# A windowed-attention and FP4 feed-forward layer: transposing loads moved to SyncE's queue, the causal mask moved into TensorE, a scratch tile moved from PSUM to SBUF

## The chip, the cores and the metric

The kernel runs on the 8 cores of one Trainium2 chip. The batch is split over the cores and no core talks to another. The time is device time in microseconds (us) of the slowest core, and less is better.

## What is computed

One pre-norm transformer layer on x of shape (32, 2048, 1024). The first half is attention with 16 heads of 64, in windows of 128 tokens: each window sees itself and the window in front of it, under a causal mask. The second half is a gated feed-forward net of width 2816 in which both inputs and all weights are rounded to a 4-bit grid, in blocks of 16 with one scale for each.

```python
def fp4_quant_dequant(x):                 # blocks of 16 along the last dim
    scale = max(abs(xb)) / 6.0            # at least 1e-12
    idx = jnp.searchsorted([0.25, 0.75, 1.25, 1.75, 2.5, 3.5, 5.0], abs(xb / scale))
    return [0, .5, 1, 1.5, 2, 3, 4, 6][idx] * sign(xb) * scale

# attention, per window of 128 queries and 256 keys
sim = einsum('bwid,bwjd->bwij', qw, kw) * 64 ** -0.5
sim = where(triu(ones((128, 256)), 129), -max, sim)       # causal
out = einsum('bwij,bwjd->bwid', softmax(sim), vw) @ wo + bo

# the layer
x = x + attention(layernorm(x))
x = x + fp4_linear(silu(fp4_linear(h, w_gate)) * fp4_linear(h, w_up), w_down)  # h = layernorm(x)
```

## The kernel before, in words

Each core has 4 sequences of 2048 tokens, cut into 16 chunks of 512 tokens (4 tiles of 128). The program is a list of instructions for each engine, written out by hand; each engine works its list strictly in order, and semaphores (one for each engine: sV for VectorE, sA for ScalarE, sP for TensorE; sG for POOL's stores, sL for SyncE's loads, sT for the transposing loads) make it wait. There are three stages with barriers between them.

**Weights.** All three feed-forward matrices are quantized in 52 jobs by VectorE (emit_quant) and written to DRAM.

**Attention,** 16 chunks. For each chunk: layernorm of four tiles, stored to DRAM (xn1s); eight transposing loads bring it back transposed (s2, L426 to L434); 24 projection groups of eight matmuls, emptied by ScalarE (make_projs, L478 to L516). Then four windows (emit_windows): for each of eight pairs of heads, TensorE computes the scores (mm_sim, four matmuls, L544), ScalarE the exponential (L570), VectorE multiplies the diagonal half by a 0/1 mask (v_mask, L581), TensorE multiplies by the values (mm_av, four matmuls, L601) and then computes the scores of the pair after next. Two PSUM score buffers and two SBUF buffers alternate. At the end of a window VectorE normalizes (L618, L622) and POOL stores. When all four are stored, eight transposing loads (s5, L645 to L652) bring the result back for the output projection (L671), and VectorE adds the residual (L690). The tail (emit_tail) then does the next chunk's first layernorm, and for each of four tiles the second layernorm and its quantization, with the next chunk's projections put between the tiles.

**Feed-forward,** 16 chunks. SyncE's list holds the residual loads l_x1 (L773 to L781: wait for the last VectorE result of the chunk before, then four loads). ScalarE's list holds l_xqt (L786 to L794: wait until the chunk before has finished its last up matmul, L787, then eight transposing loads of the quantized input) and, further on, l_hqt (L872 to L882). Each of the four tiles goes: gate matmuls (L806), silu on ScalarE (L818), up matmuls (L829), product on VectorE (v_h, L843), three quantizations of 1024, 1024 and 768 columns in place (emit_quant, L849), store to hqs by POOL. When all four tiles are stored, 22 transposing loads of hqs (l_hqt) feed 22 groups of eight matmuls (mm_dn, L891). A load waits for the matmul group two before it, as there are two SBUF buffers for it (L877), and for the load before it to have landed (L878). At the end four additions (v_res, L911), each of which waits for the store of the one before it (L909), and the next chunk's first gate group, which waits for the last addition and for l_xqt.

emit_quant on a tile: block maximum (L257), scale (L260), reciprocal (L263), absolute value into a scratch tile u (L265), u times reciprocal (L268), first comparison by one tensor_scalar (L270), three comparisons (L274), halving (L277), four comparisons (L281), sign (L286), scale (L290). Here u lies in PSUM (uoff) unless usb names a place in SBUF.

Of the kernel before, what the change touches and what calls it, by code (L numbers as in the profile page):

```python
# [9 lines left out]
BF16 = mybir.dt.bfloat16  # L10
# [34 lines left out]
F_XQ = 82944  # L45
NBF = 83968

# [46 lines left out]
def build_program(n_seq):  # L94
# [12 lines left out]
    wd_d = nc.dram_tensor("wdown", [DM, FI], F32, kind="ExternalInput").ap()  # L107
    mask_d = nc.dram_tensor("mask01", [W, W], BF16, kind="ExternalInput").ap()
    out_d = nc.dram_tensor("out", [n_tok, DM], F32, kind="ExternalOutput").ap()
    xn1s = nc.dram_tensor("xn1s", [CHUNK, DM], BF16).ap()  # L110
# [8 lines left out]
    with ExitStack() as es:  # L119
        bfar = es.enter_context(nc.sbuf_tensor("bfar", [128, NBF], BF16))  # L120
        far = es.enter_context(nc.sbuf_tensor("far", [128, NF32], F32))
        mask_sb = es.enter_context(nc.sbuf_tensor("mask_sb", [W, W], BF16))
        ones_c = es.enter_context(nc.sbuf_tensor("ones_c", [128, 1], BF16))
        ones_r = es.enter_context(nc.sbuf_tensor("ones_r", [1, 128], BF16))
# [172 lines left out]
        def p0_gp(e):  # L297
# [21 lines left out]
        p.on("gpsimd", p0_gp)  # L319
        sL.take(16)  # L320
        p.on("sync", lambda e: e.dma_start(out=mask_sb[:],
                                           in_=mask_d).then_inc(sL.h, 16))
        p.on("vector", lambda e: (e.memset(ones_c[:], 1.0),
# [97 lines left out]
        def emit_s2(cc):  # L421
            tpre1 = sT.n
            tw = sT.take(8 * 16)
            ce["tw"] = tw

            def s2(e, gq=ce["s2gq"], wg=ce["wo"], tpre1=tpre1):  # L426
                e.wait_ge(sG.h, gq)
                e.wait_ge(sP.h, wg)
                e.wait_ge(sT.h, tpre1)
                for k in range(8):  # L430
                    e.dma_start_transpose(
                        out=bfv(A_XNT + k * CHUNK, [[1, CHUNK]]),
                        in_=xn1s[:, k * 128:(k + 1) * 128]).then_inc(sT.h, 16)
            p.on("scalar", s2)  # L434
            return tw
# [87 lines left out]
        def emit_windows(cc):  # L523
            for w in range(WPC):
# [3 lines left out]
                def emit_sim(pp, w=w, norm_prev=norm_prev,  # L528
                             proj_done=ce["pdone"]):
                    pw = sP.take(1)  # L530
                    sim_incs[pp] = pw
                    guard = exp_bank_guard[pp % 2]

                    def mm_sim(e, p=pp, w=w, guard=guard,
                               norm_prev=norm_prev, proj_done=proj_done):
                        if p == 0:
                            e.wait_ge(sA.h, proj_done)
                        if guard:
                            e.wait_ge(sA.h, guard)
                        simc = PS_SIMA + (p % 2) * 1024  # L540
                        for j2 in range(2):
                            sub = j2 * 64
                            for j, sl in enumerate((w, w + 1)):
                                last = e.matmul(  # L544
                                    ps[:, simc + j2 * 512 + j * 128:
                                       simc + j2 * 512 + j * 128 + 128],
                                    bass.AP(bfar, sub * NBF + A_KT + p * 640
                                            + sl * 128,
                                            [[NBF, 64], [1, 128]]),
                                    bass.AP(bfar, sub * NBF + A_QT + p * 512  # L550
                                            + w * 128, [[NBF, 64], [1, 128]]),
                                    start=True, stop=True)
                        last.then_inc(sP.h, 1)
                    p.on("tensor", mm_sim)
# [3 lines left out]
                for p0 in range(8):  # L558
# [17 lines left out]
                    p.on("scalar", act_exp)  # L576
                    vwc = sV.take(1)

                    def v_mask(e, pt_off=pt_off, aw=aw):
                        e.wait_ge(sA.h, aw)  # L580
                        e.tensor_tensor(  # L581
                            out=bfv(pt_off + 128, [[256, 2], [1, 128]]),
                            in0=bfv(pt_off + 128, [[256, 2], [1, 128]]),
                            in1=bass.AP(mask_sb, 0,
                                        [[128, 128], [0, 2], [1, 128]]),
                            op=ALU.mult).then_inc(sV.h, 1)
                    p.on("vector", v_mask)
                    pw2 = sP.take(1)
                    pt_slot_guard[p0 % 2] = pw2

                    def mm_av(e, pt_off=pt_off, w=w, p=p0, vwc=vwc,
                              norm_prev=norm_prev):
                        e.wait_ge(sV.h, vwc)
                        if p == 0:
                            e.wait_ge(sV.h, norm_prev)
                        for j2 in range(2):
                            h = 2 * p + j2
                            for j, sl in enumerate((w, w + 1)):
                                lhsT = bfv(pt_off + j2 * 256 + j * 128,
                                           [[1, 128]])  # L600
                                last = e.matmul(  # L601
                                    ps[:, PS_AVS + h * 128:
                                       PS_AVS + h * 128 + 65],
                                    lhsT,
                                    bfv(A_VT + sl * 1040 + h * 65, [[1, 65]]),
                                    start=(j == 0), stop=(j == 1))
                        last.then_inc(sP.h, 1)
# [37 lines left out]
            def s5(e, gq=gq, tpre2=tpre2):  # L645
                e.wait_ge(sG.h, gq)
                e.wait_ge(sT.h, tpre2)
                for k in range(8):
                    e.dma_start_transpose(
                        out=bfv(A_XNT + k * CHUNK, [[1, CHUNK]]),  # L650
                        in_=aos[:, k * 128:(k + 1) * 128]).then_inc(sT.h, 16)
            p.on("scalar", s5)  # L652
            return tw2
# [95 lines left out]
        def p2_w(e):  # L749
# [8 lines left out]
            for cc in range(22):  # L758
                e.dma_start_transpose(
                    out=bfv(WDQ + cc * DM, [[1, DM]]),  # L760
                    in_=wdqs[:, cc * 128:(cc + 1) * 128]).then_inc(sT.h, 16)
        p.on("scalar", p2_w)
        barrier()
# [6 lines left out]
        for c in range(n_chunks):  # L770
# [15 lines left out]
            def l_xqt(e, c=c, pguard=up_last[0], tpre=tpre):  # L786
                e.wait_ge(sP.h, pguard)  # L787
                e.wait_ge(sT.h, tpre)
                for k in range(8):
# [3 lines left out]
                                k * 128:(k + 1) * 128]).then_inc(sT.h, 16)  # L793
            p.on("scalar", l_xqt)  # L794

            vh_inc = [vres2_last[0]]
            for t in range(TPC):
# [50 lines left out]
                for qoff, Fs in ((0, 1024), (1024, 1024), (2048, 768)):  # L848
# [3 lines left out]
                        bfv(F_H + qoff, [[16, Fs // 16], [1, 16]]),  # L852
                        Fs, uoff=PS_QU, nboff=qoff // 16)
                sG.take(16)
# [9 lines left out]
            hq_done = sG.n  # L864
            vlast = sV.n
            dn_pe = []
            for cc in range(22):
                sl = cc % 2
                guard = dn_pe[cc - 2] if cc >= 2 else None
                tw3 = sT.take(16)  # L870

                def l_hqt(e, cc=cc, sl=sl, guard=guard, hq_done=hq_done,  # L872
# [3 lines left out]
                    if guard is not None:  # L876
# [4 lines left out]
                        in_=hqs[:, cc * 128:(cc + 1) * 128]).then_inc(sT.h, 16)  # L881
                p.on("scalar", l_hqt)  # L882
                pq = sP.take(1)
# [51 lines left out]
def _mask01():  # L935
    jc = np.arange(W)[:, None]
    i = np.arange(W)[None, :]
    return (i >= jc).astype(ml_dtypes.bfloat16)

# [24 lines left out]
```

## Time and profile before

| | us |
|---|---|
| median of 2 runs | 10186.2 (10168.42 to 10203.97) |
| the profiled execution | 10234.45, span of its slowest core 10232.9 |
| cores 0 to 3, span | 10152.8 to 10232.9, mean granted TensorE clock 0.698 |
| cores 4 to 7, span | 10125.0 to 10151.3, clock 0.729 |

All rows are of core 3, the slowest. The profile gives, for each engine, the instructions with their start and duration, and for an idle time what ended it. DVE is VectorE, ACT ScalarE, PE TensorE's matmuls, PEld its weight loads, SP SyncE; a q behind the name (ACTq, SPq) is the engine's instruction queue, where the issuing of a DMA stands. The releaser behind an arrow is the event that came last before the instruction started.

### The profile page before, as it was taken

How to read it: one execution, taken by the hardware profiler on the slowest of the kernel's cores; microseconds unless marked ns; L12 is line 12 of the kernel's file. 1: busy time of each engine (PE TensorE's matmuls, PEld its weight loads, DVE VectorE, ACT ScalarE, POOL GpSimd, SP SyncE). 2: the span in 40 equal slices, each digit the busy share in tenths (PEclk: the TensorE clock that was granted, in tenths of full speed). 3: DMA queues.
4: the chain of work that ended last, by engine and by line, in shares of the span. 5: the costliest groups of instructions: out<-in, count | busy, mean ns of one | idle time of the engine just before them, and what ended most of it. 6: DMA issues, size and time to landing. Idle time of an engine off the chain costs nothing.

```text
span 10232.9 us, 60068 instructions; the slowest of 8 cores (10125.0 to 10232.9 us)
## 1 busy us (share of the span) xinstructions
PE 3956.0 (39%) x17280; PEld 1623.8 (16%) x17280; DVE 6000.2 (59%) x7333; ACT 1452.6 (14%) x2262; POOL 238.5 (2%) x445
## 2 busy tenths in 40 slices
PE   0000244455444444441444444444444434333433
PEld 0000111122211112110111111111111112111211
DVE  8999544555444455443675567456755675567555
ACT  0000132222322233220000000000000000000000
POOL 0000000000000000000000000000000000000000
PEclk9999966666666666565667666766667667776776
DMA  3111111111111111114001100110011001110110
GB/s 74 43 46 50 48 45 47 45 39 38 50 47 45 44 39 48 45 37 84 22 30 41 38 22 30 41 38 22 30 41 38 24 28 41 38 31 21 41 41 28
DMA packets 547445, 408.76 MB, mean 40 GB/s; under 512 B 479280, under 2 KB 479280, under 8 KB 546096
## 3 DMA queue, kind: packets, MB, share of 16 engines
q10 hardware_dynamic: 469184, 113.87, 5.6%
q0 software_dynamic: 51872, 189.30, 5.0%
q1 hardware_dynamic: 26064, 101.76, 3.3%
q8 instruction: 143, 2.34, 0.1%
q14 instruction: 182, 1.49, 0.1%
HBM read 118.53 MB, written 180.88 MB: 29 GB/s over the span
## 4 chain that ended last, share of the span: by engine, by line
DVE 49%; DMA 16%; PE 13%; issue 7%; DVEq 6%; ACTq 4%; ACT 4%; POOLq 0%; SPq 0%; PEldq 0%; POOL 0%
DVE bfar L281 10%; DVE bfar L274 10%; DMA bfar<-hqs 9%; DVE ps L265 3%; DVE ps L268 3%; DVE bfar L270 3%; DVE far L257 3%; PE ps L498 3%; PE ps L671 3%; DVEq L285 3%; DVE bfar L290 3%; DMA hqs<-bfar 2%; PE ps L829 2%; PE ps L806 2%; ACT bfar L570 2%
## 5 line engine op out<-in xcount | busy, mean ns | idle before, releaser
L498 PE MATMUL ps<-bfar 128*128 128x512 bf16 x3072 | 895.9, 467 | 2282.3 <-DMA bfar<-xn1s 1914.7
L281 DVE SCALAR_TENSOR_TENSOR bfar<-ps,bfar 128x1024 bf16<-128x1024 f32 (+2 forms) x1232 | 1500.4, 1218 | 96.3 <-issue 5.1
L829 PE MATMUL ps<-bfar 128*128 128x512 bf16 (+1 forms) x3072 | 811.3, 437 | 1340.9 <-ACT bfar L818 1340.9
L891 PE MATMUL ps<-bfar 128*128 128x512 bf16 x2816 | 739.3, 411 | 1233.9 <-DMA bfar<-hqs 1233.7
L274 DVE SCALAR_TENSOR_TENSOR bfar<-ps,bfar 128x1024 bf16<-128x1024 f32 (+2 forms) x924 | 1125.5, 1218 | 72.3 <-issue 3.9
L806 PE MATMUL ps<-bfar 128*128 128x512 bf16 (+1 forms) x3072 | 795.1, 431 | 706.0 <-DVE far L911 268.9
L911 DVE TENSOR_TENSOR far<-far,ps 128x1024 f32<-128x1024 f32 x64 | 78.1, 1221 | 1294.7 <-PE ps L891 1094.1
L498 PEld LDWEIGHTS ps<-bfar 128*128 128x128 bf16 x3072 | 348.6, 115 | 2829.0 <-issue 2754.0
L250 ACT ACTIVATE bfar<-bfar 128x1024 bf16<-128x1024 bf16 (+1 forms) x192 | 189.2, 985 | 3273.2 <-DVE bfar L290 2148.2
L843 DVE TENSOR_TENSOR bfar<-ps,bfar 128x2816 bf16<-128x2816 f32 x64 | 197.8, 3091 | 770.8 <-PE ps L829 569.6
L829 PEld LDWEIGHTS ps<-bfar 128*128 128x128 bf16 x3072 | 344.1, 114 | 1807.9 <-issue 1686.3
L891 PEld LDWEIGHTS ps<-bfar 128*128 128x128 bf16 x2816 | 267.6, 103 | 1704.0 <-issue 1545.5
L806 PEld LDWEIGHTS ps<-bfar 128*128 128x128 bf16 x3072 | 341.0, 112 | 1161.9 <-issue 1030.0
L671 PE MATMUL ps<-bfar 128*128 128x512 bf16 x1024 | 329.0, 493 | 344.0 <-DMA bfar<-aos 272.9
L690 DVE TENSOR_TENSOR far<-far,ps 128x1024 f32<-128x1024 f32 x64 | 78.1, 1221 | 627.4 <-PE ps L678 627.4
L818 ACT ACTIVATE bfar<-ps 128x512 bf16<-128x512 f32 (+1 forms) x384 | 179.9, 572 | 1680.1 <-PE ps L806 1680.1
L570 ACT ACTIVATE bfar<-ps,cneg,ceighth 128x512 bf16<-128x512 f32 x512 | 371.8, 774 | 265.8 <-PE ps L544 262.8
L290 DVE TENSOR_TENSOR bfar<-bfar,far 128x1024 bf16<-128x1024 bf16 (+2 forms) x308 | 375.3, 1218 | 45.8 <-DMA wgqs<-bfar 21.9
L268 DVE TENSOR_TENSOR ps<-ps,far 128x1024 f32<-128x1024 f32 (+2 forms) x308 | 377.6, 1226 | 24.0 <-issue 1.3
L581 DVE TENSOR_TENSOR bfar<-bfar,mask_sb 128x256 bf16<-128x256 bf16 x512 | 147.4, 291 | 414.7 <-ACT bfar L570 409.7
L270 DVE TENSOR_SCALAR bfar<-ps 128x1024 bf16<-128x1024 f32 (+2 forms) x308 | 375.0, 1217 | 24.9 <-issue 1.7
L601 PE MATMUL ps<-bfar 128*128 128x65 bf16 x2048 | 195.0, 236 | 333.8 <-DVE bfar L581 333.8
(67 smaller groups left out, 3301.6 us busy)
## 6 DMA issues: line engine op xcount, KB each, us to landing
hqs<-bfar POOLq DMA_DIRECT2D x64, 704.0 KB, 3.4
far<-x SPq DMA_DIRECT2D x64, 512.0 KB, 6.5
x1s<-far POOLq DMA_DIRECT2D x64, 512.0 KB, 3.0
far<-x1s SPq DMA_DIRECT2D x64, 512.0 KB, 7.3
out<-far POOLq DMA_DIRECT2D x64, 512.0 KB, 3.5
xn1s<-bfar POOLq DMA_DIRECT2D x64, 256.0 KB, 2.3
aos<-bfar POOLq DMA_DIRECT2D x64, 256.0 KB, 2.4
xqs<-bfar POOLq DMA_DIRECT2D x64, 256.0 KB, 2.4
```

Source lines behind the costliest of these rows:

```text
L257: e.tensor_reduce(out=am3, in_=xf3, axis=AX.X, op=ALU.max, apply_absolute_value=True)
L268: e.tensor_tensor(out=u3, in0=u3, in1=rc_b, op=ALU.mult)
L270: e.tensor_scalar(out=g, in0=u, scalar1=0.25, scalar2=None, op0=ALU.is_gt)
L274: e.scalar_tensor_tensor(out=g, in0=u, scalar=t, in1=g, op0=ALU.is_gt, op1=ALU.add)
L281: e.scalar_tensor_tensor(out=g, in0=u, scalar=t, in1=g, op0=ALU.is_gt, op1=ALU.add)
L290: e.tensor_tensor(out=q3, in0=g3, in1=sc_b, op=ALU.mult).then_inc(sV.h, 1)
L498: last = e.matmul(ps[:, col:col + 512], lhs_fn(k), rhs_fn(k), start=(k == 0), stop=(k == 7))
L570: e.activation(out=bfv(pt_off, [[1, 512]]), in_=bass.AP(ps, simc, [[4096, 128], [512, 2], [1, 256]]), func=AF.Exp, bias=cneg3[:], scale=ce ...
L671: e.matmul(ps[:, PS_WO + half * 512: PS_WO + half * 512 + 512], bfv(A_XNT + k * CHUNK + t * 128, [[1, 128]]), bfv(A_WO + k * DM + half * 5 ...
L806: last = e.matmul(ps[:, ns:ns + nw], bfv(F_XQT + k * CHUNK + t * 128, [[1, 128]]), bfv(WGQ + k * FI + ns, [[1, nw]]), start=(k == 0), stop ...
L829: last = e.matmul(ps[:, ns:ns + nw], bfv(F_XQT + k * CHUNK + t * 128, [[1, 128]]), bfv(WUQ + k * FI + ns, [[1, nw]]), start=(k == 0), stop ...
L891: last = e.matmul(ps[:, PS_DN + t * DM + half * 512: PS_DN + t * DM + half * 512 + 512], bfv(F_HQT + sl * 512 + t * 128, [[1, 128]]), bfv( ...
```

## The change

Five things change.

1. All transposing loads go from ScalarE's list to SyncE's: s2, s5, the weights' loads (p2_w), l_xqt and l_hqt. Each stands in SyncE's list at the place at which it stood in the program, so l_xqt of a chunk comes behind that chunk's l_x1.
2. The mask is added to the scores in TensorE: it now holds 0 and -30000, and one matmul of an identity matrix with it, in each half of the score buffer, accumulates onto the diagonal scores. VectorE's v_mask goes, and mm_av waits for ScalarE's exponential directly. The identity is one more small load at the start.
3. In the feed-forward quantization the scratch tile u lies in SBUF, in fp32, in place of PSUM.
4. The 22 loads of hqs rotate over four SBUF buffers in place of two, and wait for the matmul group four before them. The wait for the load before (L878) stays.
5. The first mm_dn waits for the last v_h in place of the last quantization.

```diff
@@ -43,7 +43,7 @@
 F_XQ = 82944
-NBF = 83968
+NBF = 84992
 
@@ -317,9 +319,11 @@
         p.on("gpsimd", p0_gp)
-        sL.take(16)
-        p.on("sync", lambda e: e.dma_start(out=mask_sb[:],
-                                           in_=mask_d).then_inc(sL.h, 16))
+        sL.take(32)
+        p.on("sync", lambda e: (e.dma_start(out=mask_sb[:],
+                                            in_=mask_d).then_inc(sL.h, 16),
+                                e.dma_start(out=ident_sb[:],
+                                            in_=ident_d).then_inc(sL.h, 16)))
         p.on("vector", lambda e: (e.memset(ones_c[:], 1.0),
@@ -431,7 +435,7 @@
                         in_=xn1s[:, k * 128:(k + 1) * 128]).then_inc(sT.h, 16)
-            p.on("scalar", s2)
+            p.on("sync", s2)
             return tw
@@ -541,7 +545,7 @@
                             for j, sl in enumerate((w, w + 1)):
-                                last = e.matmul(
+                                e.matmul(
                                     ps[:, simc + j2 * 512 + j * 128:
@@ -549,7 +553,12 @@
                                             + w * 128, [[NBF, 64], [1, 128]]),
-                                    start=True, stop=True)
+                                    start=True, stop=(j == 0))
+                            last = e.matmul(
+                                ps[:, simc + j2 * 512 + 128:
+                                   simc + j2 * 512 + 256],
+                                ident_sb[:], mask_sb[:],
+                                start=False, stop=True)
                         last.then_inc(sP.h, 1)
@@ -574,23 +583,12 @@
                     p.on("scalar", act_exp)
-                    vwc = sV.take(1)
-
-                    def v_mask(e, pt_off=pt_off, aw=aw):
-                        e.wait_ge(sA.h, aw)
-                        e.tensor_tensor(
-                            out=bfv(pt_off + 128, [[256, 2], [1, 128]]),
-                            in0=bfv(pt_off + 128, [[256, 2], [1, 128]]),
-                            in1=bass.AP(mask_sb, 0,
-                                        [[128, 128], [0, 2], [1, 128]]),
-                            op=ALU.mult).then_inc(sV.h, 1)
-                    p.on("vector", v_mask)
                     pw2 = sP.take(1)
                     pt_slot_guard[p0 % 2] = pw2
 
-                    def mm_av(e, pt_off=pt_off, w=w, p=p0, vwc=vwc,
+                    def mm_av(e, pt_off=pt_off, w=w, p=p0, aw=aw,
                               norm_prev=norm_prev):
-                        e.wait_ge(sV.h, vwc)
+                        e.wait_ge(sA.h, aw)
                         if p == 0:
@@ -649,7 +647,7 @@
                         in_=aos[:, k * 128:(k + 1) * 128]).then_inc(sT.h, 16)
-            p.on("scalar", s5)
+            p.on("sync", s5)
             return tw2
@@ -759,7 +757,7 @@
                     in_=wdqs[:, cc * 128:(cc + 1) * 128]).then_inc(sT.h, 16)
-        p.on("scalar", p2_w)
+        p.on("sync", p2_w)
         barrier()
@@ -791,7 +789,7 @@
                                 k * 128:(k + 1) * 128]).then_inc(sT.h, 16)
-            p.on("scalar", l_xqt)
+            p.on("sync", l_xqt)
 
@@ -850,7 +848,7 @@
                         bfv(F_H + qoff, [[16, Fs // 16], [1, 16]]),
-                        Fs, uoff=PS_QU, nboff=qoff // 16)
+                        Fs, usb=X_SB + 4096 + 2048, nboff=qoff // 16)
                 sG.take(16)
@@ -862,11 +860,11 @@
             hq_done = sG.n
-            vlast = sV.n
+            vlast = vh_inc[0]
             dn_pe = []
             for cc in range(22):
-                sl = cc % 2
-                guard = dn_pe[cc - 2] if cc >= 2 else None
+                sl = cc % 4
+                guard = dn_pe[cc - 4] if cc >= 4 else None
                 tw3 = sT.take(16)
@@ -879,7 +877,7 @@
                         in_=hqs[:, cc * 128:(cc + 1) * 128]).then_inc(sT.h, 16)
-                p.on("scalar", l_hqt)
+                p.on("sync", l_hqt)
                 pq = sP.take(1)
@@ -935,7 +933,11 @@
     i = np.arange(W)[None, :]
-    return (i >= jc).astype(ml_dtypes.bfloat16)
+    return np.where(i >= jc, 0.0, -30000.0).astype(ml_dtypes.bfloat16)
+
+
+def _ident():
+    return np.eye(W, dtype=ml_dtypes.bfloat16)
 
```

## Rows read from the trace of the kernel before

**Rows 1.** The page: its head, and the chain that ended last, by engine.
```profile
span 10232.9 us, 60068 instructions; the slowest of 8 cores (10125.0 to 10232.9 us)
...
DVE 49%; DMA 16%; PE 13%; issue 7%; DVEq 6%; ACTq 4%; ACT 4%; POOLq 0%; SPq 0%; PEldq 0%; POOL 0%
```

**Rows 2.** Windows, attention and feed-forward: stretch, length, busy time of each engine.
```profile
1262.00:4541.00 3279.00, 1536.07 (x8052) 642.20 (x8052) 1612.68 (x3127) 978.64 (x1563) 130.96 (x243) 0.62 0.14 43
...
4785.00:10233.00 5448.00, 2345.70 (x8960) 952.75 (x8960) 3234.23 (x3200) 365.92 (x577) 68.03 (x128) 0.68 0.11 33
```

**Rows 3.** Timeline around one feed-forward chunk's end: start, duration, engine, line, idle before.
```profile
5121.97 10.44 ACTq L790 DMA_TRANSPOSE bfar<-xqs  x8
...
5140.36 1.22 DVE L911 TENSOR_TENSOR far<-far,ps 128x1024 f32<-128x1024 f32 x1 [3.62 <-DMA out<-far]
5141.67 1.74 SPq L776 DMA_DIRECT2D far<-x1s  x4
...
5141.73 13.23 PE L806 MATMUL ps<-bfar 128*128 128x512 bf16 x48 [17.43 <-DVE far L911]
```

**Rows 4.** Waits of SyncE's queue: total us, times, longest.
```profile
SPq L774 <- DVE far L911: 5071.9, 15, 354.5
```

**Rows 5.** Timeline: chunk 0 of the feed-forward, and a later issue of residual loads.
```profile
4785.32 12.32 ACTq L790 DMA_TRANSPOSE bfar<-xqs  x8
...
4799.65 11.98 PE L806 MATMUL ps<-bfar 128*128 128x512 bf16 x48 [214.22 <-DMA bfar<-xqs]
...
5480.74 3.23 SPq L776 DMA_DIRECT2D far<-x1s  x4
```

**Rows 6.** Timeline of one attention chunk around s2.
```profile
2459.26 0.54 POOL L414 DMA_DIRECT2D xn1s<-bfar  x1 [6.26 <-DVE bfar L222]
...
2462.44 10.15 ACTq L431 DMA_TRANSPOSE bfar<-xn1s  x8
...
2475.57 18.62 PE L498 MATMUL ps<-bfar 128*128 128x512 bf16 x64 [47.56 <-DMA bfar<-xn1s]
```

**Rows 7.** DMA issues of the whole span: count, KB each, median us to landing.
```profile
xn1s<-bfar POOLq DMA_DIRECT2D x64, 256.0 KB, 2.3
```

**Rows 8.** Instructions by line and shape: count, busy us, mean ns, idle before.
```profile
L270 DVE TENSOR_SCALAR bfar<-ps 128x1024 bf16<-128x1024 f32 x236 | 289.0, 1224 | 19.1 <-issue 1.3
...
L286 DVE TENSOR_TENSOR bfar<-bfar 128x1024 bf16<-128x1024 bf16 x236 | 163.5, 693 | 18.0 <-issue 0.4
...
L265 DVE SCALAR_TENSOR_TENSOR ps<-far 128x1024 f32<-128x1024 f32 x108 | 133.2, 1233 | 8.1
...
L270 DVE TENSOR_SCALAR bfar<-ps 128x768 bf16<-128x768 f32 x64 | 61.3, 957 | 5.2 <-issue 0.4
...
L222 DVE TENSOR_SCALAR bfar<-far 128x1024 bf16<-128x1024 f32 x64 | 52.0, 813 | 5.1
```

**Rows 9.** The chain that ended last, where a down projection starts: start, duration, what.
```profile
5060.06 2.56 DMA bfar<-hqs
...
5062.75 3.58 PE ps L891 x8
...
5066.46 2.66 DMA bfar<-hqs
```

**Rows 10.** The chain that ended last, inside one attention window.
```profile
2574.21 0.79 ACT bfar L570
...
2575.53 0.38 PE ps L601 x4
...
2576.40 0.79 ACT bfar L570
```

**Rows 11.** Timeline: score matmuls of two pairs at once, and of one.
```profile
2571.09 0.61 PE L544 MATMUL ps<-bfar 64*128 64x128 bf16 x8
...
2573.65 0.40 PE L544 MATMUL ps<-bfar 64*128 64x128 bf16 x4
```

## What the change will do to the time, and why

> **What bounds the kernel now.** I read the page first. The chain that ended last lies on VectorE for half of the span, on DMA for 16% and on TensorE for 13% [rows 1]: no engine is busy throughout, and the time is a sum of steps that wait for each other. Then busy time by stage, since the change touches two stages in different ways [rows 2]. Attention takes 3279 us with TensorE busy for 1536 and VectorE for 1613; feed-forward takes 5448 us with VectorE busy for 3234. Both are chains of hand-overs, so I cost each edit only where it lies on the chain.
>
> The timeline around the end of a feed-forward chunk shows the chain to watch [rows 3]. Every stretch there has one engine at work: eight transposing loads of the next chunk's input are issued by ScalarE from 5121.97 for 10.44 us, while the additions and their stores run; the fourth addition ends at 5140.36 + 1.22 = 5141.58, and the next chunk's first gate matmul starts 0.15 us later, at 5141.73. The loads had long landed. Then come gate, silu, up, and VectorE's quantizations.
>
> **Part 1a: l_xqt behind l_x1.** In SyncE's list l_xqt now stands behind l_x1, and l_x1 waits for the last addition of the chunk before. SyncE waits for exactly that, 15 times [rows 4]. So the eight loads that were hidden can be issued only when the additions are over, and the gate matmuls wait for them. In the new order: 0.09 us from the addition to the first residual load (5141.67); four residual loads are issued in 1.74 us [rows 3], once in 3.23 [rows 5]; then eight transposing loads, from first issue to first matmul. Such a set took 13.13 us when it ran alone (2475.57 - 2462.44) [rows 6], and 14.33 us at the start of the feed-forward stage, where the residual loads were issued at the same moment (4799.65 - 4785.32) [rows 5]. With 1.8 and 13.6 the gate starts 0.09 + 1.8 + 13.6 = 15.5 us after the addition in place of 0.15: +15.3 us. From 0.09 + 1.74 + 13.13 to 0.09 + 3.23 + 14.33 that is +14.8 to +17.5. Nothing covers it: TensorE, ScalarE and VectorE all need the gate. 15 chunks give +230 us, and chunk 0, whose loads already ran into its gate, +2 for the residual issues: +232 (224 to 265).
>
> **Part 1b: s2, s5, l_hqt.** These keep their place on the chain. s5 and l_hqt wait for POOL's stores on a ScalarE that has nothing else to do, so the same wait moves to SyncE at no gain. The x loads that SyncE issues in attention wait for the end of the tail before, which VectorE passes before it can do any of the four windows that s5 waits for; so they delay neither. s2 gains a little. Its condition is the last xn1 store, issued at 2459.26 and landing 2.3 us later, 2461.56 [rows 6, 7]; ScalarE came to it only at 2462.44, behind a square, a sum and a root. With 0.1 us for the wait that is -0.8 us for 15 chunks, -12 (0 to -15). ScalarE is free 10 us earlier after s2, but its next work that others wait for is the emptying of the projections, which wait for the loads themselves.
>
> What an issue costs on SyncE no row shows. ScalarE is occupied for 10.44 / 8 = 1.3 us by each transposing load [rows 3]. SyncE's plain loads take 1.74 / 4 = 0.44 each; POOL's 0.54. I take no difference. About 728 of these loads now lie one behind the other on the chain (352 hqs, and 8 each in 16 s2, 16 s5, 15 l_xqt), so each 0.1 us of difference would be 73 us; this is the widest unknown. The Trainium skill (DMA: Bandwidth & Descriptors, SWDGE vs HWDGE vs iDMA) says that a DMA issued from ScalarE goes by the same hardware path as one from SyncE; by it the sum stays as it is, and no run here shows it yet.
>
> **Part 2: the mask in TensorE.** In a window the chain goes exponential, mask, values, next scores, next exponential [rows 10]. From the end of an exponential (2574.21 + 0.79 = 2575.00) to the values matmul (2575.53) are 0.53 us, with VectorE between. A direct hand-over to TensorE takes 0.15 us where VectorE gives it (5141.58 to 5141.73, above); I take that for ScalarE's too. So each such hop gets 0.38 shorter; three lie on a window's chain, and a fourth, behind the normalization, loses the mask's own 0.30: -1.44 us. Against it three of the window's score steps carry two more matmuls each, with a weight load of the identity. From below: eight score matmuls take 0.61 us and four 0.40 [rows 11], 0.05 for one more. From above: four values matmuls, of 65 columns and with full weight loads, take 0.38 [rows 10], under 0.1 each, and 128 columns may take half as much again: 0.15. I take 0.1 each, as the columns are those of the lower row and the weight loads those of the upper: +0.2 a step, +0.6 in a window. 64 windows times (-1.44 + 0.6) = -54 us (-73 to -35). VectorE's own freed time is worth nothing, as it waited there.
>
> **Part 3: u in SBUF.** Feed-forward quantization is on the chain throughout, so each microsecond of VectorE counts there. The only instruction with one tensor input and u as that input is L270: 1.224 us for 1024 columns and 0.957 for 768, from PSUM [rows 8]. The nearest row that reads fp32 from SBUF and writes bf16 is L222 with 0.813, though it also takes two scalars from memory. A two-columns-a-cycle instruction without them is L286, 0.693. A tile has two of 1024 and one of 768: 2 x (1.224 - 0.693) + 0.4 = 1.46 us, or 2 x 0.411 + 0.3 = 1.13 by L222. Over 64 tiles -93 to -72; I take -90, near L286's end, as the constants of L270 are immediates and L222's come from memory. The Trainium skill (VectorE: DVE Perf Modes, The perf-mode tier table) states two elements a cycle for an fp32 tensor_scalar in SBUF and at most one for fp32 from PSUM; L222 at 0.813 for 1024 columns, against 1.224, agrees. L265, L268, L274 and L281 take two tensors and stay at 1.2 us.
>
> **Parts 4 and 5: four buffers, earlier down start.** The third load of hqs waited for the first, cold matmul group (5062.75 + 3.58 = 5066.33, issue at 5066.46) [rows 9]. Without that it goes 2 x 2.67 us after 5060.06, at 5065.4: -1.1 us per chunk, once, since eight warm matmuls (13.23 / 48 = 0.28 each [rows 3], 2.2 us) are shorter than a load (2.66), and L878 still puts the loads in single file. 16 chunks: -18 (-20 to 0). Part 5 gives nothing: the first down matmul waits for a load that waits for the store that waits for the quantization.
>
> **The sum.** +232 - 12 - 54 - 90 - 18 = +58 us. The profiled execution took 10234.45 us, so it would be 10292 by its own clock; it stands 48 us above the median of the runs shown, to which I carry the difference: 10186.2 + 58 = 10244 us.
>
> **The rivals.**
> *SyncE issues a transposing load slower.* Then 728 steps pay for it. It decides (over 2%, 204 us) from (204 - 58) / 728 = 0.20 us each, with 0.3 us each 10244 + 218 = 10462. Nothing in the profile speaks for it but that no such load was ever issued there. Chance 0.07.
> *SyncE issues it faster.* Its plain loads at 0.44 leave room. It takes (204 + 58) / 728 = 0.36 us each to be faster by over 2%; 0.4 each gives 9953. Against it: in the single file of hqs loads it is the landing, 2.56 to 2.66 us from the start of the issue [rows 9], that sets the beat. Chance 0.05.
> *L270 keeps its time, or the added matmuls eat the mask's gain.* +90 or +54: 10334 or 10298; both: 10388, just short of 2%. L222 speaks against the first. Chance 0.09.
> *The loads stay hidden.* It would need SyncE to reach l_xqt before the additions end, against rows 4 and the list: 10244 - 230 = 10014. Chance 0.03.
> *Two-input instructions on an SBUF u change pace.* Slower: seven of them in each quantization at half rate would cost 7 x 2816 / 0.96 ns = 20.5 us a tile, 1314 us in all: 11558. L265 with two fp32 SBUF sources took 1.233 us, the same as from PSUM [rows 8]. Faster: half the time would give some 9590. Chance 0.01 each. The Trainium skill (Vector Engine (DVE) Microarchitecture Reference, Points that are easy to get wrong) states that halving for two sources in SBUF that are not bf16; L265 disagrees.
>
> **How the numbers follow.** The forecast of +58 has the remaining 0.74, and its own range is 10200 to 10330 (terms at their bounds: 224 - 15 - 73 - 93 - 20 = +23, and 265 - 35 - 72 = +158, widened below by a few hundredths of a microsecond per load). To hold 8 in 10 it takes in the third rival's single misses: 10165 to 10350. Two percent, 204 us, is about what a measurement of this kernel can tell from no change. Faster by more: 0.06; slower by more: 0.08; within: 0.86.
>
> **What would show it.** Right: TensorE idle some 33 us before each first gate group, released by a load of xqs and not by L911; SyncE's transposing loads starting 2 us after the last addition; L270 at about 0.7 us in feed-forward and unchanged elsewhere; two exponentials of a window 2.0 us apart in place of 2576.40 - 2574.21 = 2.19; third hqs load on the 2.7 us beat; attention about 65 us shorter and feed-forward about 125 longer. Wrong: an issue on SyncE far from 1.3 us, L274 or L281 off 1.22 us, or a gate that starts behind L911 as before.

## The result, and the profile after

The changed kernel takes 10385.5 us (median), the kernel before beside it 10203.7; the ratio is 1.019, with a 95% interval of 1.016 to 1.022. The forecast was 1.006 (+58 us); by the ratio the kernel got 196 us slower (the medians differ by 182), beyond the upper end of the range. Two parts did what was forecast, and one went the other way: the mask in TensorE, forecast as a gain of 54 us, is a loss of 109 to 126 us.

The spans of the two profiled executions differ by 10441.2 - 10232.9 = 208 us. Where they come from is read from the first and the last transposing load of a kind; 15 chunk periods lie between them. First the changed kernel, the lines' summary rows (least, median and longest ns, first and last start):

```profile
L647 SPq DMA_TRANSPOSE bfar<-aos x128: 1122/1261/1272, 1315.1 to 4643.8; - x128
L877 SPq DMA_TRANSPOSE bfar<-hqs x352: 1122/1123/1138, 5143.3 to 10415.6; - x176
```

and the kernel before:

```profile
L649 ACTq DMA_TRANSPOSE bfar<-aos x128: 1122/1262/1630, 1307.2 to 4555.5; - x128
L879 ACTq DMA_TRANSPOSE bfar<-hqs x352: 1122/1124/1128, 5060.1 to 10207.3; - x176
```

From first to last, attention went from 3248.3 us to 3328.7 (+80) and feed-forward from 5147.2 to 5272.3 (+125). The forecast had attention 65 us shorter and feed-forward 125 longer. So the miss lies in attention. That feed-forward came out to the microsecond is luck: the rows are of one core in each kernel and cover 15 of the 16 chunks. The same rows of the other cores give 3195 to 3251 us for attention and 5096 to 5176 for feed-forward in the kernel before; averaged over the eight cores the two stretches grew by 92 and by 131 us. A second thing stands in these rows: a transposing load occupies SyncE exactly as long as it did ScalarE, 1.12 us at least and 1.26 in a row.

In feed-forward the gate waits for the loads of xqs, as forecast. SyncE and TensorE at the end of a chunk, timeline of the changed kernel:

```profile
5143.32 59.16 SPq L877 DMA_TRANSPOSE bfar<-hqs  x22
5222.44 1.77 SPq L774 DMA_DIRECT2D far<-x1s  x4
5224.36 13.07 SPq L788 DMA_TRANSPOSE bfar<-xqs  x8
...
5239.08 13.25 PE L804 MATMUL ps<-bfar 128*128 128x512 bf16 x48 [32.67 <-DMA bfar<-xqs]
```

This answers [rows 3]: the eight loads started at 5121.97 while the additions ran, and the gate 0.15 us after the last addition. Now the residual loads take 1.77 us, and from the first load of xqs to the gate are 5239.08 - 5224.36 = 14.72 us. From SyncE's wake-up to the gate that is 16.6 us, against the 15.4 of the forecast's steps (0.09 before it left out). Issuing the eight took 13.07 us right behind the residual loads, against 10.44 in the kernel before. The wait in front of the gate over all chunks:

```profile
PE ps L804 <- DMA bfar<-xqs: 713.0, 16, 211.2
```

and in the kernel before:

```profile
PE ps L806 <- DVE far L911: 268.9, 15, 18.8
```

Without chunk 0 that is (713.0 - 211.2) / 15 = 33.5 us, where it was 268.9 / 15 = 17.9: 15.5 us more for each chunk.

In attention a window went from 9.80 to 11.77 us. The start of the normalization marks it; VectorE's timeline of the changed kernel:

```profile
2609.33 0.26 DVE L616 RECIPROCAL far<-ps 128x16 f32<-128x16 f32 x1 [10.21 <-PE ps L599]
...
2621.10 0.26 DVE L616 RECIPROCAL far<-ps 128x16 f32<-128x16 f32 x1 [10.21 <-PE ps L599]
```

and of the kernel before:

```profile
2581.13 0.26 DVE L618 RECIPROCAL far<-ps 128x16 f32<-128x16 f32 x1 [0.70 <-PE ps L601]
...
2590.93 0.26 DVE L618 RECIPROCAL far<-ps 128x16 f32<-128x16 f32 x1 [0.70 <-PE ps L601]
```

64 windows by 1.97 us are 126 us. (Some windows are a little longer: over all windows of each trace the mean went from 9.87 to 11.81 us, 124 us in all.) The chain that ended last shows what fills the window now, in the changed kernel (L548 scores, L557 mask, L599 values):

```profile
2600.59 0.33 PE ps L548 x2
2600.91 0.22 PE ps L557
2601.13 0.22 PE ps L599 x4
2601.35 0.33 PE ps L548 x2
2601.68 0.22 PE ps L557
2601.90 0.33 PE ps L548 x2
2602.22 0.22 PE ps L557
2602.45 0.22 PE ps L599 x4
```

It stays on TensorE without a gap. A step is 2 x (0.33 + 0.22) + 0.22 = 1.32 us. The exponential (0.79) and the hand-overs have dropped out of the chain: with two buffers in turn they now lie beside TensorE's work. TensorE is busy for 32.5 of 35 us here (first row), and for 21.2 of 41 before (second row); both at a granted clock of 0.50, the level of 1.2 GHz:

```profile
2597.00:2632.00 35.00, 32.47 (x240) 16.98 (x240) 4.46 (x6) 18.48 (x24) 1.62 (x3) 0.50 0.08 30
```

```profile
2562.00:2603.00 41.00, 21.18 (x248) 12.07 (x248) 15.82 (x41) 21.73 (x30) 2.26 (x5) 0.50 0.25 78
```

### The profile page after: what moved, and what is told of

The parts are those of the page before. It is cut to its first block, busy times and chain, and to the rows that moved or that the text cites. A ratio compares the mean times of both kernels' runs of the same rounds, so it can differ in the third digit from the quotient of the medians.

```text
span 10441.2 us, 61061 instructions; the slowest of 8 cores (10357.1 to 10441.2 us)
## 1 busy us (share of the span) xinstructions
PE 4396.5 (42%) x18304; PEld 1811.2 (17%) x18304; DVE 5762.9 (55%) x6821; ACT 1476.7 (14%) x2262; POOL 238.5 (2%) x445
## 4 chain that ended last, share of the span: by engine, by line
DVE 47%; PE 17%; DMA 16%; DVEq 6%; issue 6%; SPq 6%; ACT 2%; ACTq 0%; POOLq 0%; PEldq 0%; POOL 0%
DVE bfar L283 10%; DVE bfar L276 10%; DMA bfar<-hqs 9%; DVE far L259 3%; DVEq L287 3%; PE ps L669 3%; PE ps L548 3%; DVE bfar L292 3%; PE ps L502 3%; DVE bfar L272 2%; DVE far L270 2%; DVE far L267 2%; PE ps L827 2%; PE ps L557 2%; DMA hqs<-bfar 2%
## 5 line engine op out<-in xcount | busy, mean ns | idle before, releaser
L502 PE MATMUL ps<-bfar 128*128 128x512 bf16 x3072 | 902.8, 469 | 2251.2 <-DMA bfar<-xn1s 1894.7
L827 PE MATMUL ps<-bfar 128*128 128x512 bf16 (+1 forms) x3072 | 820.2, 441 | 1266.8 <-ACT bfar L816 1266.8
L889 PE MATMUL ps<-bfar 128*128 128x512 bf16 x2816 | 789.3, 434 | 1125.8 <-DMA bfar<-hqs 1125.6
L804 PE MATMUL ps<-bfar 128*128 128x512 bf16 (+1 forms) x3072 | 827.9, 445 | 914.2 <-DMA bfar<-xqs 713.0
L283 DVE SCALAR_TENSOR_TENSOR bfar<-far,bfar 128x1024 bf16<-128x1024 f32 (+1 forms) x768 | 872.7, 1136 | 60.2 <-issue 3.4
L502 PEld LDWEIGHTS ps<-bfar 128*128 128x128 bf16 x3072 | 349.4, 115 | 2804.0 <-issue 2770.5
L276 DVE SCALAR_TENSOR_TENSOR bfar<-far,bfar 128x1024 bf16<-128x1024 f32 (+1 forms) x576 | 654.5, 1136 | 45.0 <-issue 2.6
L827 PEld LDWEIGHTS ps<-bfar 128*128 128x128 bf16 x3072 | 347.0, 114 | 1740.3 <-issue 1662.2
L283 DVE SCALAR_TENSOR_TENSOR bfar<-ps,bfar 128x1024 bf16<-128x1024 f32 (+1 forms) x464 | 628.1, 1354 | 36.2 <-issue 1.7
L804 PEld LDWEIGHTS ps<-bfar 128*128 128x128 bf16 x3072 | 348.9, 115 | 1395.3 <-issue 1337.0
L889 PEld LDWEIGHTS ps<-bfar 128*128 128x128 bf16 x2816 | 279.4, 106 | 1633.5 <-issue 1576.0
L276 DVE SCALAR_TENSOR_TENSOR bfar<-ps,bfar 128x1024 bf16<-128x1024 f32 (+1 forms) x348 | 471.1, 1354 | 27.1 <-issue 1.3
L669 PE MATMUL ps<-bfar 128*128 128x512 bf16 x1024 | 330.6, 495 | 337.6 <-DMA bfar<-aos 266.5
L579 ACT ACTIVATE bfar<-ps,cneg,ceighth 128x512 bf16<-128x512 f32 x512 | 396.1, 777 | 357.4 <-PE ps L557 350.1
L548 PE MATMUL ps<-bfar 64*128 64x128 bf16 x2048 | 395.9, 294 | 15.3 <-ACT bfar L518 15.3
```

The lines of the kernel that those rows point to most:

```text
L276: e.scalar_tensor_tensor(out=g, in0=u, scalar=t, in1=g, op0=ALU.is_gt, op1=ALU.add)
L283: e.scalar_tensor_tensor(out=g, in0=u, scalar=t, in1=g, op0=ALU.is_gt, op1=ALU.add)
L502: last = e.matmul(ps[:, col:col + 512], lhs_fn(k), rhs_fn(k), start=(k == 0), stop=(k == 7))
L548: e.matmul(ps[:, simc + j2 * 512 + j * 128: simc + j2 * 512 + j * 128 + 128], bass.AP(bfar, sub * NBF + A_KT + p * 640 + sl * 128, [[NBF, ...
L579: e.activation(out=bfv(pt_off, [[1, 512]]), in_=bass.AP(ps, simc, [[4096, 128], [512, 2], [1, 256]]), func=AF.Exp, bias=cneg3[:], scale=ce ...
L669: e.matmul(ps[:, PS_WO + half * 512: PS_WO + half * 512 + 512], bfv(A_XNT + k * CHUNK + t * 128, [[1, 128]]), bfv(A_WO + k * DM + half * 5 ...
```

## The experiments

The ratios below are to the kernel before, run beside each on the same chip.

**The mask back on VectorE.** The changed kernel without part 2: no mask matmul, and v_mask is in VectorE's list again.

```diff
-                            last = e.matmul(
-                                ps[:, simc + j2 * 512 + 128:
-                                   simc + j2 * 512 + 256],
-                                ident_sb[:], mask_sb[:],
-                                start=False, stop=True)
...
-                        e.wait_ge(sA.h, aw)
+                        e.wait_ge(sV.h, vwc)
```

> The changed kernel with part 2 alone undone: VectorE multiplies by the 0/1 mask again, no mask matmul. Theory A (the mask matmuls made TensorE the bound of the windows: a window takes 11.77 us in the changed kernel's trace against 9.80 before): windows return to 9.8 us, 64 x 1.97 = 126 us come back, ratio to before 1.0192 - 0.0123 = 1.007. Rival theory B (windows got slower because SyncE issues the loads or because u lies in SBUF): windows stay near 11.8 us and the ratio near 1.019.

Measured 1.0085 (1.006 to 1.011), 10288.6 us: 0.0107 of the time, 109 us, came back, and the difference of the intervals holds the 126 of the windows. VectorE's timeline has the windows at 9.80 us again:

```profile
2549.49 0.26 DVE L622 RECIPROCAL far<-ps 128x16 f32<-128x16 f32 x1 [0.70 <-PE ps L605]
...
2559.30 0.26 DVE L622 RECIPROCAL far<-ps 128x16 f32<-128x16 f32 x1 [0.70 <-PE ps L605]
```

The loads on SyncE and u in SBUF are still there, so theory B falls.

**l_xqt in front of l_x1.** The two blocks change places in SyncE's list.

```diff
+            p.on("sync", l_xqt)
             p.on("sync", l_x1)
-            p.on("sync", l_xqt)
```

> The changed kernel with l_xqt put in front of l_x1 in SyncE's list, nothing else. If the queue's order is what exposes the eight loads of xqs: TensorE's idle time before the first gate group falls from 33 us to about 18, with L909's addition as releaser, 15 x 15.3 + 2 = 232 us less, ratio 1.0192 - 0.0227 = 0.9965. If instead these loads are slow on SyncE's queue for another reason, or collide with the stores of the result, less than half of that.

Measured 0.9977 (0.9952 to 1.0003), 10191.3 us: 0.0215 less than the changed kernel, 219 us. The addition releases the gate again in 15 chunks, and the loads of xqs only in the first:

```profile
PE ps L804 <- DVE far L909: 260.5, 15, 20.3
PE ps L804 <- DMA bfar<-xqs: 210.5, 1, 210.5
```

The wait before the gate is 17.4 us again, 16.1 less a chunk. The order in the queue was the cause. The eight loads were issued in 10.7 to 11.5 us there, so that they are slow on SyncE for another reason falls.

**Both.** The edits of the two runs above together.

> Both of the above at once. What is left of the change are the other loads on SyncE, u in SBUF and four buffers. If the two losses are independent they add: 126 + 232 = 358 us less than the changed kernel, ratio 0.984, about 10042 us. From the terms left: 64 x 1.46 = 93 us for u, 16 x 1.7 = 27 for the hqs loads, some 40 in attention: 160 us under before, the same. If they hide each other, ratio 0.99 or more.

Measured 0.9836 (0.9795 to 0.9877), 10040.1 us. The two losses add up within the noise (0.0107 + 0.0215, against 0.0356 for both together): they sit in different stages.

**u in SBUF alone,** on the kernel before.

```diff
-                        Fs, uoff=PS_QU, nboff=qoff // 16)
+                        Fs, usb=X_SB + 4096 + 2048, nboff=qoff // 16)
```

> The kernel before with part 3 alone: u in SBUF in the feed-forward quantization. L270 falls from 1.224 to 0.693 us and from 0.957 to 0.56: 64 x 1.46 = 93 us less, plus 0.008 us for each of 384 instructions that wrote PSUM (3 us): ratio 0.9906. Rival: VectorE's two-column mode holds up POOL's descriptor writing or something else on the chain, and less than half arrives: ratio above 0.995.

Measured 0.9891 (0.9855 to 0.9927), 10106.6 us: -111 us, with 93 inside the interval. The rows of this run, by line and shape:

```profile
L268 DVE TENSOR_TENSOR far<-far 128x1024 f32<-128x1024 f32 x128 | 156.9, 1226 | 9.9 <-issue 0.4
L265 DVE SCALAR_TENSOR_TENSOR far<-bfar 128x1024 f32<-128x1024 bf16 x128 | 156.8, 1225 | 9.9 <-issue 0.4
...
L270 DVE TENSOR_SCALAR bfar<-far 128x1024 bf16<-128x1024 f32 x128 | 88.8, 694 | 10.2 <-issue 0.4
...
L270 DVE TENSOR_SCALAR bfar<-far 128x768 bf16<-128x768 f32 x64 | 35.8, 559 | 5.3 <-issue 0.4
```

L270 takes 0.694 us in place of 1.224 [rows 8], and the two instructions that now write u to SBUF, L268 with both inputs in fp32 SBUF, stay at 1.226.

**Where the mask matmuls stand.** Three runs on the question why two matmuls cost so much. In the first both stand behind all four scores:

```diff
-                            last = e.matmul(
+                        for j2 in range(2):
+                            last = e.matmul(
                                 ps[:, simc + j2 * 512 + 128:
                                    simc + j2 * 512 + 256],
                                 ident_sb[:], mask_sb[:],
                                 start=False, stop=True)
```

> The changed kernel with both mask matmuls behind all four score matmuls, in place of one behind each half; same work, same result. Theory R (row halves): score matmuls of the two halves use different rows of the array and overlap (four took 0.35 us before); a full-height mask matmul between them ends that, so a step takes 2 x 0.33 + 2 x 0.22 = 1.10 us. With the masks last it takes 0.35 + 0.44 = 0.8, so a window falls from 11.77 to about 9.8 us (the exponentials become the limit) and the time by 120 us, ratio 1.007. Theory P (a mask matmul waits for the score it accumulates onto): the second mask still follows its score, the first one no longer: a gain of at most 0.1 us a step, 8 x 0.1 x 64 = 51 us, ratio 1.014. Theory C (six matmuls simply cost 1.1 us at this clock): no change.

Measured 1.0046 (1.0029 to 1.0064), 10255.3 us. The same matmuls in another order take 0.0146 of the time less, 149 us. A window takes 9.48 us, below the 9.80 of the kernel before:

```profile
2537.31 0.26 DVE L617 RECIPROCAL far<-ps 128x16 f32<-128x16 f32 x1 [7.92 <-PE ps L600]
...
2546.79 0.26 DVE L617 RECIPROCAL far<-ps 128x16 f32<-128x16 f32 x1 [7.92 <-PE ps L600]
```

The chain inside a window of this run (L548 scores, L558 mask, L580 exponential, L600 values):

```profile
2540.21 0.79 ACT bfar L580
...
2541.13 0.38 PE ps L600 x4
2541.51 0.33 PE ps L548 x4
2541.84 0.34 PE ps L558 x2
...
2542.32 0.79 ACT bfar L580
...
2543.24 0.38 PE ps L600 x4
```

Four scores take 0.33 us together, what two took between the masks. The chain runs through ScalarE again.

The second keeps the order of the changed kernel, but the mask matmuls write to unused columns, so the kernel leaves out the causal mask:

```diff
-                                ps[:, simc + j2 * 512 + 128:
-                                   simc + j2 * 512 + 256],
+                                ps[:, simc + j2 * 512 + 256:
+                                   simc + j2 * 512 + 384],
                                 ident_sb[:], mask_sb[:],
-                                start=False, stop=True)
+                                start=True, stop=True)
```

> The changed kernel with the mask matmuls in the same places and of the same size, but each writes to 128 unused PSUM columns of its bank and accumulates onto nothing; the causal mask is thereby left out. Theory R: windows stay at 11.77 us, as the rows of the array are what is held. Theory P: each mask matmul gets cheaper by the wait, windows under 10.5 us.

One execution: 10405.3 us, and windows as in the changed kernel, 11.77 us:

```profile
2612.10 0.26 DVE L616 RECIPROCAL far<-ps 128x16 f32<-128x16 f32 x1 [10.21 <-PE ps L599]
...
2623.87 0.26 DVE L616 RECIPROCAL far<-ps 128x16 f32<-128x16 f32 x1 [10.21 <-PE ps L599]
```

The windows take the same time without accumulation, and theory P falls.

The third keeps order and accumulation, and gives each mask matmul half the height, on the rows of its scores (half of the mask is left out):

```diff
-                                ident_sb[:], mask_sb[:],
+                                bass.AP(ident_sb, sub * 128,
+                                        [[128, 64], [1, 128]]),
+                                bass.AP(mask_sb, sub * 128,
+                                        [[128, 64], [1, 128]]),
                                 start=False, stop=True)
```

> The changed kernel with mask matmuls of half height: 64 rows of the identity and of the mask, on the same rows of the array as the scores of their half (half of the mask is thereby left out). They still accumulate onto the scores. Theory R: the halves overlap again and a step takes about 0.5 us; a window falls to some 9.0 us, bound by exponential, hand-over, values, scores. Theory P: no change, 11.8 us.

One execution: 10247.0 us. The six matmuls of a step take 0.47 us in place of 1.10:

```profile
2542.06 0.38 PE ps L602 x4
2542.44 0.34 PE ps L548 x4
2542.77 0.13 PE ps L557 x2
```

and a window 8.76:

```profile
2529.69 0.26 DVE L619 RECIPROCAL far<-ps 128x16 f32<-128x16 f32 x1 [7.20 <-PE ps L602]
...
2538.45 0.26 DVE L619 RECIPROCAL far<-ps 128x16 f32<-128x16 f32 x1 [7.20 <-PE ps L602]
```

Number, order and accumulation are those of the changed kernel; only the height differs. Theory C falls too, and theory R is what is left of the three.

**Four loads of hqs in flight.** On both undone, each buffer gets a semaphore of its own and the wait for the load before goes.

```diff
-                    e.wait_ge(sT.h, tw3 - 16)
+                    if cc == 0:
+                        e.wait_ge(sT.h, sT_now)
...
-                        in_=hqs[:, cc * 128:(cc + 1) * 128]).then_inc(sT.h, 16)
+                        in_=hqs[:, cc * 128:(cc + 1) * 128]
+                    ).then_inc(sH[sl].h, 16)
```

> On top of both undone (l_xqt in front, mask on VectorE): each of the four hqs buffers gets a semaphore of its own and the wait for the load before goes, so up to four transposing loads are in flight. The single file of 22 loads at 2.67 us (about 59 us) should turn into TensorE's pace, 22 x 2.0 to 2.3 us plus 5 us at the start, 50 to 53 us: 7 to 9 us a chunk, 110 to 145 us in all, ratio about 0.972. If loads in flight slow each other to 2.6 us each, no gain over both undone (0.984).

Measured 0.9609 (0.9576 to 0.9642), 9804.5 us: 0.0227 below both undone, 232 us, more than the 110 to 145 expected. The timeline shows why:

```profile
4988.14 37.13 SPq L889 DMA_TRANSPOSE bfar<-hqs  x22
```

```profile
4991.06 39.93 PE L902 MATMUL ps<-bfar 128*128 128x512 bf16 x176 [63.77 <-DMA bfar<-hqs]
```

TensorE runs all 176 matmuls without a gap, 0.227 us each, at a granted clock of 0.95. I had taken 2.0 to 2.3 us for eight from groups with a wait before each, some at a lower granted clock; in one piece eight take 1.82. From the first load to the last matmul are 42.9 us here, where 50 to 53 were expected. (Five of the 16 chunks take 46 to 51 us; the granted clock of the four longest is 0.78 to 0.79.) Part 4 of the change had bought the four buffers for this and left the wait in place that kept all but one load from being in flight.

**All that helped, together.** The edits of e2 (l_xqt in front), e5 (masks last) and e8 (four in flight) on the changed kernel.

> The version that the runs so far point to: the changed kernel with l_xqt in front of l_x1, both mask matmuls behind all four score matmuls, and four hqs loads in flight on four semaphores. From the trace of e5 a window takes 9.53 us with the masks last and 9.87 with the mask on VectorE, so against e8 (ratio 0.9609) 64 x 0.34 = 22 us less: ratio 0.959, about 9780 us. Rival: the gain of the masks in e5 came with something else, and the ratio stays at 0.961 or above; 0.002 is within the interval of three rounds, so the trace's window decides.

Measured 0.9596 (0.9552 to 0.964), 9762.4 us. Against e8's 0.9609 the ratio can't tell them apart, so the 22 us are not shown by the times; the trace has the shorter window, 9.48 us (the 9.53 and 9.87 of the expectation are means over a whole trace):

```profile
2550.63 0.26 DVE L618 RECIPROCAL far<-ps 128x16 f32<-128x16 f32 x1 [7.92 <-PE ps L601]
...
2560.11 0.26 DVE L618 RECIPROCAL far<-ps 128x16 f32<-128x16 f32 x1 [7.92 <-PE ps L601]
```

It is 6% faster than the changed kernel (0.9596 / 1.0192) and 4% faster than the one before.

**The loads alone,** on the kernel before, l_xqt in front.

```diff
-            p.on("scalar", s2)
+            p.on("sync", s2)
...
-            p.on("scalar", l_hqt)
+            p.on("sync", l_hqt)
```

> The kernel before with the transposing loads on SyncE's list, l_xqt in front of l_x1, and nothing else of the change. The terms seen in traces: s2 starts 0.74 us earlier, a set of eight lands 0.35 us sooner in s2 and in s5, and 22 hqs loads take some 0.5 us less: 16 x 1.9 = 31 us, ratio 0.997. Rival: attention outside the windows got 2.9 us a chunk shorter in e1's trace, of which these terms explain 1.4; if the queue is the cause of all, 16 x 3.4 = 54 us, ratio 0.9947. Second rival: nothing, 1.000.

Measured 0.9992 (0.9971 to 1.0012): between -30 and +12 us. The 31 us expected lie at the interval's edge, the second rival (no difference) lies inside it, and the rival of 54 us falls. The queue change by itself is worth next to nothing.

## Why the prediction was wrong

Step by step, in its order.

**l_xqt behind l_x1: right.** Forecast +232 (224 to 265); e2 gives 219 by the ratios, and the wait in front of the gate 15 x 16.1 = 242 against e2 or 15 x 15.5 = 233 against the kernel before. The mechanism, the place and the fact that nothing covers it held, and so did the bounds of the whole step: from the last addition's end (5221.14 + 1.22) to the gate are 16.72 us, 16.6 more than the 0.15 of before. The set of eight by itself took 14.72 us in this chunk, 0.4 above the upper of its two rows (14.33, with the residual loads beside it), so the upper row would have been the better choice than the middle.

**The other loads: right in size, and the widest unknown was none.** An issue costs the same on both engines. The forecast of -12 us lies inside e10's -30 to +12. In e10's trace the stretch of attention is 20 us shorter than before in the mean of the eight cores (3192 against 3212).

**The mask: the step that failed, in sign and size.** The prediction put "0.1 each, 0.2 for two" for the added matmuls, with 0.3 for two as the upper bound. In the changed kernel a step of scores takes 1.10 us, and four scores alone 0.33 (e5): the two mask matmuls cost 0.77 us, 0.38 each. Even with the masks in their best place, behind all scores, the two take 0.34 us (e5), above the upper bound of 0.3; the window gets 0.32 us shorter there, about 20 us in all, and not 54. The half that was right is the hand-over: from exponential to values are 2541.13 - (2540.21 + 0.79) = 0.13 us in e5's chain (0.15 was taken), in place of 0.53.

What failed first is how the bounds were made. They came from the spacing of matmuls that were all alike: one more score matmul among scores [rows 11], one more values matmul among values. In e5's trace the four scores of a step start at 2541.442, 2541.449, 2541.523 and 2541.530; where the pair of one half stands alone, in the changed kernel, its two start at 2601.286 and 2601.368, 0.082 us apart. So the four are two such pairs, one 0.007 us behind the other: the upper and the lower half of the array work at once. A full-height matmul between the halves parts them. TensorE's timeline of the changed kernel shows what each passage costs, from start to start:

```profile
2601.29 0.39 PE L548 MATMUL ps<-bfar 64*128 64x128 bf16 x2
2601.61 0.29 PE L557 MATMUL ps<-mask_sb,ident_sb 128*128 128x128 bf16 x1
2601.83 0.39 PE L548 MATMUL ps<-bfar 64*128 64x128 bf16 x2
2602.16 0.29 PE L557 MATMUL ps<-mask_sb,ident_sb 128*128 128x128 bf16 x1
2602.24 0.43 PE L599 MATMUL ps<-bfar 128*128 128x65 bf16 x4
```

From a mask to half-height scores are 0.22 us, from the last score to a mask 0.24 (2601.611 - 2601.368), but from a mask to the values, of full height too, only 0.08. So the height of the neighbour counts, and not the mask's own work: each change of height takes 0.18 (from the last values to the scores, 2601.286 - 2601.107) to 0.24 us, and the changed kernel has four in a step where e5, e7 and the kernel before have two. By the chain's rows the same comes out as 2 x 0.33 in place of 0.33 for the scores and 0.22 for each mask: 0.33 + 0.44 = 0.77, the whole added time. That it is the height that does it is shown by e7, where only the height of the mask matmuls differs (with it half of the mask is left out); that the order decides is shown by e5. Why a change of height costs this much, by the load of the weights or by the matmul behind it, no run separates. The Trainium skill (TensorE: Matmul & The Clock Gate, The mechanism) says that a weight load overlaps a running matmul only when the two use different row groups. e6 and e7 would fit, with 0.22 us for each mask with all rows, wherever it writes, and 0.13 us for two with half of them. e8 speaks against it as a general rule: its 176 full-height matmuls have a weight load of 0.10 us each and still start 0.227 us apart without a gap, so the loads ran beside matmuls on the same rows.

What failed second is the model of the window. The sum added each step's extra time to the old chain. With 1.10 us of scores and 0.22 of values for each pair, TensorE's own work is 1.32 us a pair, where the old loop took 2576.40 - 2574.21 = 2.19 for two pairs, 1.10 each [rows 10]. TensorE is the bound from there: two pairs take 2 x 1.32 = 2.6 us, where the forecast had 2.0, and the chain no longer passes through the exponentials at all. The gain of 1.44 us a window on hand-overs was then worth nothing: 8 x 1.32 = 10.6 us of TensorE, and the rest at the window's ends, make 11.77. The rival "the added matmuls eat the mask's gain" was priced at no more than +54, since it only let the gain go to zero; an engine that becomes the bound had no price of its own. The range had a slip besides: its upper end of 10330 lies below the 10186 + 158 = 10344 of its own terms. The measured time lies above either.

**u in SBUF: right.** -93 by the trace's durations (0.694 and 0.559 us), -111 (-148 to -74) by the run, -90 forecast.

**Four buffers: right in kind.** The chain of the changed kernel, where a down projection starts, answers [rows 9]:

```profile
5143.32 2.62 DMA bfar<-hqs
...
5149.14 3.29 DMA bfar<-hqs
```

The third load starts 5.82 us after the first, 6.40 before; no matmul stands between them on the chain any more. The forecast had 1.1 us a chunk, and this chunk shows 0.6 (its second load started 0.35 us late for a reason that the profile doesn't name). Over all 16 chunks the way from the first load to the last matmul went from 63.8 to 62.2 us in the mean, on the slowest core of each trace; that is 1.7 a chunk or 27 us, where 18 were forecast. No run has parts 4 and 5 alone, so this is read and not tested. What more loads in flight can give, 232 us in e8, lay behind the wait that stayed.

**The sum.** With the mask at +126, in place of -54, the steps give 58 + 180 = 238 us; the runs have 196 (165 to 227), and the traces 208. With the +109 that e1's times give for the mask it is 58 + 163 = 221, inside the interval, so these runs show nothing that is left over. For attention the account closes by the traces too: 15 x 4 x 1.97 = 118 us for the windows less the 20 of e10's loads make 98, and the mean of the eight cores grew by 92.

## What to carry to other kernels

Before adding a matmul to a burst of small ones, look at which rows of the array its neighbours use: a full-height one between half-height ones cost here their overlap and two more changes of height, and moving it behind the burst gave 149 us for the same work. When work moves to another engine, add up that engine's whole work in the loop and compare it with the loop's time first; savings on hand-overs count only while the chain still passes through them. And in a queue that is worked in order a load waits for the condition of the one in front of it too, so the load with the early condition goes first.

## What the runs showed that I had not expected

TensorE stayed at the lower of its two clock levels in the windows of the changed kernel, granted 0.50 in a stretch in which matmul rows fill 32.5 of 35 us. Being busy by the profile's rows did not bring the higher level here. What the windows would take at it no run shows.

Transposing loads overlapped: 22 were issued in 37.1 us with up to four in flight, at TensorE's pace, and in 59.2 us in single file. And an fp32 tensor_scalar of 1024 columns drops from 1.224 to 0.694 us when its input moves from PSUM to SBUF, while instructions with two tensor inputs keep 1.225 to 1.233 us in either memory.
